# Relative attention: score tiles of 16 queries and 16 heads in place of 32 queries and 8 heads

## What was changed

`LB`, the queries of a tile, goes from 32 to 16, and a tile takes all 16 heads. The tile keeps 256 columns, and there are still 32 tiles for each element and 8 for each quarter. For each key tile it has 16 content matmuls of 16 columns (before: 8 of 32) and 8 position matmuls of 32 columns, 16 heads x 2 queries (before: 16 of 16 columns, 8 heads x 2 queries). ScalarE writes runs of 16 contiguous elements where it wrote 32. All heads of the last queries are now ready only with the last tile, and the early half of the last quarter's value sum is gone.

```diff
--- before.py
+++ after.py
@@ -26,7 +26,7 @@
     B, T, D = dram["L0_attn_x"].shape
     H, DH = 16, 8
     HT = H // 2
-    LB = 32
+    LB = 16
     P = 128
     NT = T // P
     E = dram["L0_ffn_gate_w"].shape[1]
@@ -54,7 +54,7 @@
     LEAD = 4
     SCORED = 3 * HT + HT
     WIN_MAX = [(j, h0) for half in (0, HT) for j in range(NT) for h0 in range(half, half + HT, 4)]
-    NS = NT * (P // LB) * 2
+    NS = NT * (P // LB)
     NSQ = NS // NT
 
     ctx = ExitStack()
@@ -139,7 +139,7 @@
         tc = sb("tc", [P, 8, NT])
         roots = sb("roots", [P, 2, NT])
         wparts = sb("wparts", [P, T], BF16)
-        mcol = sb("mcol", [P, 2, HT * LB])
+        mcol = sb("mcol", [P, 2, H * LB])
         cm = sb("cm", [P, 2])
         pause = sb("pause", [P, 1])
         one = sb("one", [P, 1])
@@ -625,15 +625,14 @@
                 pr = probs[:, 0:NT * H * P].rearrange("p (k h l) -> p k h l", k=NT, h=H)
 
                 for t in range(NS):
-                    q, hh = t // 2, t % 2
                     if t >= NSQ and t % NSQ == 0:
 
                         act.wait_ge(s_pv["rel"], i * 4 + t // NSQ)
                     act.wait_ge(s_rsh, i * NS + t + 1)
                     b = 2 * (t % 3)
-                    l = q % (P // LB) * LB
-                    nc.scalar.activation(pr[:, :, hh * HT:hh * HT + HT, l:l + LB],
-                                         PS[:, b:b + 2, :].rearrange("p b (k h l) -> p (b k) h l", k=2, h=HT),
+                    l = t % (P // LB) * LB
+                    nc.scalar.activation(pr[:, :, :, l:l + LB],
+                                         PS[:, b:b + 2, :].rearrange("p b (k h l) -> p (b k) h l", k=2, h=H),
                                          ACT.Exp).then_inc(s_ex["rel"], 1)
 
                     if t + 2 >= NSQ + 3 and (t + 2) % NSQ == 3:
@@ -1421,14 +1420,14 @@
 
                 def scores(t, kt):
 
-                    l0, hh = t // 2 * LB, t % 2
+                    l0 = t * LB
                     if kt == 0 and t >= 3:
                         pe.wait_ge(s_ex["rel"], base + t - 2)
-                    qs = q_stack[:, hh * HT:hh * HT + HT, l0:l0 + LB]
+                    qs = q_stack[:, :, l0:l0 + LB]
                     out = PS[:, 2 * (t % 3) + kt // 2, kt % 2 * 2 * P:kt % 2 * 2 * P + 2 * P]\
-                        .rearrange("p (h l) -> p h l", h=HT)
-                    for h in range(HT):
-                        mm(out[:, h, :], k_stack[:, hh * HT + h, kt * P:kt * P + P], qs[:, h, :],
+                        .rearrange("p (h l) -> p h l", h=H)
+                    for h in range(H):
+                        mm(out[:, h, :], k_stack[:, h, kt * P:kt * P + P], qs[:, h, :],
                            start=(kt % 2 == 0 and h == 0), stop=True, skip_group_check=True)
                     for u in range(LB // 2):
 
@@ -1457,21 +1456,20 @@
                                       sel_c[:, c, :], crow[:], start=False, stop=True, skip_group_check=True)
                     last.then_inc(s_rsh, 1)
 
-                def sum_quarter(q, first=0, end=4):
-
-
-                    pe.wait_ge(s_ex["rel"], base + (q + 1) * NSQ - (1 if end == 2 else 0))
+                def sum_quarter(q):
+
+
+                    pe.wait_ge(s_ex["rel"], base + (q + 1) * NSQ)
                     if q >= 1:
                         pe.wait_ge(s_or["rel"], i * 4 + q)
                     pr = probs[:, 0:NT * H * P].rearrange("p (k h l) -> p k h l", k=NT, h=H)
-                    for g in range(first, end):
+                    for g in range(4):
                         for kt in range(NT):
                             for r in range(4):
                                 last = mm(PS[32 * r:32 * r + VW, 7, g * P:g * P + P], v0[:, kt, 4 * g + r, :],
                                           pr[:, kt, 4 * g + r, :], start=(g == 0 and kt == 0), stop=True,
                                           skip_group_check=True, tile_position=(0, 32 * r))
-                    if end == 4:
-                        last.then_inc(s_pv["rel"], 1)
+                    last.then_inc(s_pv["rel"], 1)
 
                 def project_quarter(q):
                     pe.wait_ge(s_otc["rel"], i * 4 + q + 1)
@@ -1498,15 +1496,13 @@
                         transpose_tiles(7, y_t.rearrange("p (j t) -> p j t", j=NT)).then_inc(s_yt[1], 1)
                     if 1 <= t <= NS:
                         transpose_row_max(t - 1)
-                    if t == NS:
-                        sum_quarter(NT - 1, 0, 2)
                     if t > NSQ and t % NSQ == 1:
 
                         if not final and t // NSQ == 2:
                             pe.wait_ge(s_ct, i + 2)
                         if not final and t // NSQ == 3:
                             pe.wait_ge(s_qkf["mla"], i * 2 + 4)
-                        sum_quarter(t // NSQ - 1, 2 if t > NS else 0)
+                        sum_quarter(t // NSQ - 1)
                     if t >= NSQ + 2 and t % NSQ == 2:
                         transpose_quarter("rel", t // NSQ - 1)
                     if t >= NSQ + 3 and t % NSQ == 3:
```

## What the kernel has to compute

```python
# second layer, per element: L = 512 tokens, 16 heads of 8
q = split_heads(lin(x, Wq, bq))
k = split_heads(lin(x, Wk, bk))
v = split_heads(lin(x, Wv, bv))
r = jnp.arange(L)
idx = r[None, :] - r[:, None] + (MAX_LEN - 1)
rel = rel_emb[idx]
qk = jnp.einsum('bhld,bhrd->bhlr', q, k) / np.sqrt(HEAD_DIM)
qk = qk + jnp.einsum('bhld,lrd->bhlr', q, rel)
att = jax.nn.softmax(qk, axis=-1)
out = jnp.einsum('bhlr,bhrd->bhld', att, v)
out = out.transpose(0, 2, 1, 3).reshape(B, L, D_MODEL)
return lin(out, Wo, bo)
```

## Where the time went without the edit

| | us |
|---|---|
| median of 3 runs | 6250.98 (6250.66 to 6254.7) |
| span of the profiled execution | 6247.3 |
| PE (matmul) busy | 5133.8 (82%) |
| PEld (weight load) busy | 3691.6 (59%) |
| DVE (VectorE) busy | 3314.4 (53%) |
| ACT (ScalarE) busy | 1703.3 (27%) |
| POOL (GpSimd) busy | 550.3 (9%) |

### Profiler output for the unedited kernel

One profiled execution on the slowest core, in us unless ns is written; L12 is line 12 of the kernel. 1 busy time (PEld: TensorE's weight loads), 2 busy tenths in 40 slices (PEclk: granted clock), 3 DMA queues, 4 the chain that ended last, 5 costly groups with the idle time before them and its releaser, 6 DMA issues.

```text
span 6247.3 us, 184580 instructions
## 1 busy us (share of the span) xinstructions
PE 5133.8 (82%) x81408; PEld 3691.6 (59%) x81568; DVE 3314.4 (53%) x7181; ACT 1703.3 (27%) x2385; POOL 550.3 (9%) x514
## 2 busy tenths in 40 slices
PE   2797878979788797887968879688796987968879
PEld 1484564846648465474754747557475574845648
DVE  3464555546455464555545546455464554645555
ACT  1222222222222322223223232222222222222322
POOL 1000011000110001001010100001000010000100
PEclk9898998989899898998989889898898988989989
DMA  3101111111111011110111111111111111011110
GB/s 79 35 17 33 30 36 35 19 25 30 39 32 24 20 30 40 31 26 19 30 40 31 25 29 25 36 29 25 34 20 36 29 30 33 17 36 30 34 35 5
DMA packets 95261, 188.40 MB, mean 30 GB/s; under 512 B 18128, under 2 KB 87128, under 8 KB 87456
## 3 DMA queue, kind: packets, MB, share of 16 engines
q1 hardware_dynamic: 89088, 126.06, 7.6%
q10 hardware_dynamic: 5376, 50.34, 5.9%
HBM read 126.99 MB, written 48.32 MB: 28 GB/s over the span
## 4 chain that ended last, share of the span: by engine, by line
issue 79%; PE 9%; POOL 7%; DMA 2%; SPq 1%; DVE 1%; ACT 1%; POOLq 0%; another core or an unknown queue 0%; DVEq 0%; ACTq 0%; PEldq 0%
PE ps L1436 2%; POOL q_f L458 1%; POOL k_parts L461 1%; PE ps L1431 1%; POOL k_f L459 1%; POOL k_parts L457 1%; DMA scr_mla_k<-k_parts 1%; SPq L313 1%; POOL k_parts L455 1%; PE ps L1410 1%; PE ps L1386 1%; POOL rstd L431 1%; POOL q_plain L456 1%; PE ps L1387 1%; SPq L284 1%
## 5 line engine op out<-in xcount | busy, mean ns | idle before, releaser
L1436 PE MATMUL ps<-q_stack,rel_stack 128*128 128x16 bf16 x32768 | 1129.8, 175 | 0.0
L1436 PEld LDWEIGHTS ps<-q_stack,rel_stack 128*128 128x128 bf16 x32768 | 971.9, 97 | 0.0
L635 ACT ACTIVATE probs<-ps 128x1024 f32<-128x1024 f32 x512 | 524.8, 1025 | 1403.2 <-PE ps L1456 1403.2
L1431 PE MATMUL ps<-q_stack,k_stack 128*128 128x32 bf16 x16384 | 728.5, 177 | 6.7 <-PE ps L1410 6.7
L1431 PEld LDWEIGHTS ps<-q_stack,k_stack 128*128 128x128 bf16 x16384 | 644.3, 96 | 73.7 <-issue 62.1
L1006 DVE TENSOR_REDUCE mcol<-ps 128x256 f32<-128x1024 f32 x512 | 627.2, 1225 | 96.6 <-PE ps L1436 71.5
L887 DVE TENSOR_REDUCE negmax<-ps 128x1 f32<-128x384 f32 (+6 forms) x528 | 389.1, 797 | 344.1 <-PE ps L1157 342.4
L1155 PE MATMUL ps<-k_stack,q_stack 128*128 128x128 bf16 (+3 forms) x992 | 286.1, 350 | 307.9 <-DMA q_stack<-scr_mla_q 253.9
L964 DVE SCALAR_TENSOR_TENSOR probs<-ps,bu,probs 114x512 f32<-114x512 f32 x384 | 287.9, 750 | 405.1 <-ACT probs L615 405.1
L615 ACT ACTIVATE probs<-ps,bg 114x512 f32<-114x512 f32 x384 | 263.9, 687 | 746.9 <-PE ps L1387 746.5
L1410 PE MATMUL ps<-probs,wd 114*128 114x512 f32 x768 | 396.1, 600 | 39.6 <-DVE probs L979 38.4
(11 more groups left out here) (230 smaller groups left out, 8304.1 us busy)
## 6 DMA issues: line engine op xcount, KB each, us to landing
k_stack<-zrow_d SPq DMA_DIRECT2D x16, 768.0 KB, 7.6
k_stack<-scr_rel_k ACTq DMA_DIRECT2D x32, 384.0 KB
k_stack<-scr_rel_k ACTq DMA_DIRECT2D x32, 256.0 KB
scr_mla_q<-q_plain SPq DMA_DIRECT2D x48, 128.0 KB, 2.4
scr_mla_k<-k_parts SPq DMA_DIRECT2D x48, 128.0 KB, 2.5
k_stack<-scr_mla_k ACTq DMA_DIRECT2D x16, 384.0 KB
q_stack<-scr_mla_q SPq DMA_DIRECT2D x16, 384.0 KB
scr_win_q<-q_plain SPq DMA_DIRECT2D x48, 128.0 KB, 2.4
```

The lines of the kernel that those rows point to most:

```text
L635: nc.scalar.activation(pr[:, :, hh * HT:hh * HT + HT, l:l + LB], PS[:, b:b + 2, :].rearrange("p b (k h l) -> p (b k) h l", k=2, h=HT), ACT ...
L1431: mm(out[:, h, :], k_stack[:, hh * HT + h, kt * P:kt * P + P], qs[:, h, :], start=(kt % 2 == 0 and h == 0), stop=True, skip_group_check=True)
L1436: last = mm(out[:, :, 2 * u:2 * u + 2], rel_stack[:, c:c + P], qs[:, :, 2 * u:2 * u + 2], start=False, stop=True, skip_group_check=True)
```

## Expected

The prediction took TensorE's matmuls to set the pace in the relative attention. It summed 6251 us for the kernel before, 0 and 0.5 for the later value sum to 6251.5 us, range 6238 to 6282.

## On the chip

The edit cost 0.88% of the run time.

The change made the kernel slower: 6297.88 us (6290.09 to 6306.55) against 6252.81 us for the kernel before (four runs now), 45 us more. The quotient of the two medians is 1.0072; the ratio on record is 1.0088, with a 95% interval of 1.0071 to 1.0104 that holds both. The profiled execution has a span of 6297.7 us, 50.4 more than before.

A forecast was written before the change was run, and what follows sets the result against it.

The forecast's parts named there:

- an instruction is paid for, not a column: Relative attention's matmuls: 24 instructions and 512 columns per key tile before and after, so 0.61 us again.
- The way to slower: Position matmuls reading and writing 16 pairs no longer hide under 25 ns: +2 ns on 16,384, 6284 us; slower had chance 0.23.
- TensorE sets the pace: In the relative attention, TensorE's matmuls of 128x128 weights and few columns were taken to set the time.
- The tail: Last value sum without its early half: -0.1 to +1.1 us per element, hidden by query loads; +0 to +1 us in all.
- Reductions, exponentials and shifts: In the relative attention, these keep their element counts; expected effect 0.

## Review

### Why the prediction failed

**The main cause of the outcome.** The change turned each position matmul from a read of 8 pairs of queries into a read of 16 pairs, and TensorE takes 30 ns and not 25 ns from one such matmul to the next; there are 16,384 of them, and the kernel took 6297.88 us in place of 6252.81. The changed kernel with only this read made contiguous (the scores still written as pairs) took 6244.7 us, 0.9995 times the kernel before on the same chip (0.9978 to 1.0012); with only the write made contiguous it took 6302.24 us, 1.0088 times (1.0056 to 1.0121), which is the ratio of the change itself. So the read of the moving operand is the cause, and the write is not.

**The step that failed: "an instruction is paid for, not a column".** It was forecast that 24 matmuls and 512 columns per key tile take 0.61 us before and after, since 32-column and 16-column matmuls both took 25 to 26 ns. The rows behind it had 32 columns in one run, and 8 pairs in 16 columns; neither is 16 pairs in 32 columns. The step took two variables at a time: the count of columns had been seen to be free at one run, the broken read to be free at 8 runs. It carried both to a shape that no row showed. Measured: 30.1 ns per position matmul, 0.04 us more per key tile, 0.65 in place of 0.61 us. The same 32 columns read as 8 runs of 4 took 25.0 ns each, and the kernel 1.0001 times the kernel before (0.9988 to 1.0015). A price for each run of 30.1 / 16 = 1.9 ns, hidden under 25 ns where 8 runs take 15, fits all these rows; it is an estimate, and a price that depends on the length of the run is not excluded.

The Trainium skill, page "SBUF — State Buffer", section "Door 1: The DMA port swizzle", states that SBUF has 16-byte lines and that each access which crosses to a new one pays a penalty, with at least two hits per line needed for the full rate. The measurements go the same way: 16 bf16 pairs far apart cost 30 ns, 8 runs 25 ns, one run of 32 25 ns. That 8 pairs show no penalty does not speak against it, as each matmul takes 25 ns anyway. That the lines are the reason was not shown: no run changed the lines and kept the runs.

**The way to slower was named, and its size was too small.** The prediction had 0.23 for slower and described pairs that no longer hide under 25 ns, at +2 ns and 6284 us; no row stood behind the 2 ns. The mechanism was this one. Its size was +5 ns, and at the prediction's own way of counting, every nanosecond on the path, that gives 16,384 x 5.0 = 82 us, 6333 us; measured were 45 us between the medians and 50 between the profiled executions. The prediction didn't separate read from write.

**"TensorE sets the pace" held for only a part of the time, and that halved the loss.** 8 x 4 slower matmuls are 0.16 us per tile and 5.1 us per element. But twice in a tile TensorE can wait for VectorE, with the wait hidden by matmuls in flight. The first wait is for the maximum over the key tiles. In a plain tile, one without a quarter's transposition or projection, it set the period before, 3.42 us: with VectorE's maximum cut from 1.23 to 0.69 us the plain tile of the kernel before took 3297 in place of 3417 ns, and the run 0.9968 times its time (0.9955 to 0.9981). So the plain tiles absorbed 0.12 us there and grew by about 0.01. The second wait is for VectorE's reduction of the transposed maximum, and every tile has it: the transposition of the row maximum starts 55 ns after that reduction has ended, before and after. From the start of the content matmuls ahead of it to this transposition it takes 0.68 us in both kernels, although the position matmuls in between start 25 and 30 ns apart. So the fourth key tile's 0.04 us goes into this wait, and most tiles where the first wait does not count grew by 0.12 to 0.14 us and not by 0.16 (behind a value sum from 3406 to 3538 ns, the tile after it from 3532 to 3647). Where the granted clock is 1.00 throughout, the stage takes 124.97 us before and 127.36 after, 2.39 more in place of 5.1; the last element, which prepares no next one, takes 120.31 and 122.33.

**A small part of the loss is the granted clock.** The mean over all 16 elements is not 2.39 but 2.71 us. Within the stage an element runs at a granted clock of 0.50, the level of 1.2 GHz, for 3.6 us on the mean before and 4.5 after. Against the stages that have none of it, this costs 0.67 us per element before and 1.02 after. So of the 43 us that the stages grew in the two profiled executions, some 38 are the slower matmuls and 5 to 6 the clock (an estimate from these means). That the change brings more of the lower clock is not shown: in the traces of the other kernels it was 1.1 to 7.7 us per element.

**The tail was forecast rightly in direction and place, and too small.** The value sum at the end was to finish up to 1.1 us later per element and be hidden behind the next element's load of queries, save for the last element. Measured: 1.37 us later on the mean. The sum takes 5.8 us on the mean, 6.30 in the first element, where 3.9 to 5.1 were allowed: the 5.1 had one half of it at the rate of 1.94 us, but more than half of it ran at the granted clock of 0.50. With the early half alone taken out of the kernel before, the run took 1.0006 times its time (0.9994 to 1.0018), and TensorE's wait for that load fell from 253.9 to 234.9 us. Only the last element's sum, 2.5 us later after the full change, has no load to hide behind.

**Reductions, exponentials and shifts: 0, as forecast.** The exponential, which now writes 64 runs of 16 and not 32 of 32, takes 1025 ns before and after.

### What to carry to other kernels

When a matmul is so short that its fixed time hides its columns, look at the moving operand's access pattern as a second thing that must hide: here 8 separate runs fitted under 25 ns and 16 runs of 2 elements didn't. A shape is only covered by a row if the columns and the number of runs are both covered. Before pricing a slower instruction at its full count, find for each kind of tile what ends its period: an engine that seems to be always busy may still be waiting for another's round trip, and start-to-start times of its groups show this where the idle time in the rows doesn't.

### What the hardware showed that was not expected

- A bf16 matmul with 128x128 weights and 32 columns takes 25.1 ns from start to start with one run of 32 or 8 runs of 4, and 30.1 ns with 16 runs of 2. Whether the 32 scores are written into PSUM as one run or as 16 pairs changes nothing that shows (30.1 against 30.1 ns with the queries read in pairs, 25.1 against 25.1 with a contiguous read). The Trainium skill, page "PSUM — Partial Sum Buffer", section "Specifications (TRN2)", states that any non-contiguous access pattern slows matmuls significantly; these writes of 8-byte pairs, accumulated at a distance of 16 scores, don't bear that out, and the measurement decides. It decides for these short matmuls only: a slower write that still fits under 25 ns would not show.
- The 128 matmuls of a quarter's value sum take 3.69 us within the stage and 5.17 at its end, in the kernel without the early half. The clock makes the difference. Windows of the kernel before (busy time of each engine, granted clock, DMA share, GB/s): the stage, the first half of the sum at its end, and the second half:

```profile
341.00:467.00 126.00, 124.61 (x3828) 118.56 (x3828) 80.30 (x167) 36.62 (x40) 8.84 (x8) 1.00 0.04 10
470.00:472.50 2.50, 2.50 (x49) 1.98 (x52) 0.78 (x3) 0.00 (x0) 0.00 (x0) 0.50 1.31 184
474.80:476.80 2.00, 1.94 (x64) 1.66 (x64) 0.00 (x0) 0.00 (x0) 0.00 (x0) 1.00 0.68 98
```

  Through 126 us of nearly unbroken matmuls the granted clock is 1.00, the level of 2.4 GHz. After the last scores TensorE mostly waits, 1.03 us busy of the 2.60 from 466.5 to 469.1, and the clock then falls to 0.50, the level of 1.2 GHz. The first half of the sum, 64 matmuls, took 3.13 us, most of it at 0.50. The second, after the clock had risen again, took 1.94 us at 1.00, about the rate within the stage, where 128 take 3.69.
